# Grouped attention, expert choice and row sending in one stage by sequences, with the q*k products on VectorE

**Profile.** The page is one execution under the profiler, slowest core; times in us unless marked ns, Lnnn a source line. Parts: engine busy times, 40 slices in busy tenths (PEclk is TensorE's granted clock), DMA queues, the critical chain, the costliest instruction groups (busy, mean ns, idle before and its releaser), DMA issues. The chain is left out here.

```text
span 2464.5 us, 26679 instructions
## 1 busy us (share of the span) xinstructions
PE 1738.2 (71%) x6288; PEld 972.6 (39%) x6288; DVE 1470.6 (60%) x1862; ACT 1165.4 (47%) x1468; POOL 1568.3 (64%) x1055
## 2 busy tenths in 40 slices
PE   7946886100299456538878878888887888887888
PEld 6845664100188322113433333343343343343344
DVE  4646665500011127796896887887886797878820
ACT  1443442000144146516756757757756757655322
POOL 1238885077400237987978978968977976977710
PEclk9967888555599777769999989999999999998989
DMA  2600000021144124656655655765655655666600
GB/s 68 240 21 1 1 1 0 30 96 46 67 164 161 64 88 164 223 189 212 217 196 192 219 200 186 231 197 192 222 192 169 230 200 182 213 221 209 210 14 9
DMA packets 119099, 353.58 MB, mean 143 GB/s; under 512 B 17057, under 2 KB 33881, under 8 KB 118688
## 3 DMA queue, kind: packets, MB, share of 16 engines
q1 hardware_dynamic: 110752, 336.02, 40.4%
q0 software_dynamic: 8192, 15.89, 2.0%
HBM read 309.63 MB, written 43.12 MB: 143 GB/s over the span
## 5 line engine op out<-in xcount | busy, mean ns | idle before, releaser
L1533 POOL TENSOR_TENSOR m_h<-m_h,m_Cs 128x1024 f32<-128x1024 f32 x256 | 606.6, 2375 | 181.3 <-POOLq L1532 158.1
L1308 DVE TENSOR_TENSOR_SCAN m_h<-m_dA,ps 128x1024 f32<-128x1024 f32 x256 | 585.2, 2286 | 90.0 <-DVEq L1305 71.2
L1593 PE MATMUL ps<-m_h,const 128*128 128x512 f32 x512 | 266.9, 651 | 110.4 <-PEq L1591 110.4
L1296 DVE TENSOR_TENSOR ps<-m_Bs,ps 128x1024 f32<-128x1024 f32 x256 | 313.6, 1225 | 49.0 <-DVEq L1292 41.6
L1145 ACT ACTIVATE m_dA<-m_delta,m_rate 128x1024 f32<-128x1024 f32 x256 | 282.3, 1142 | 58.7 <-ACTq L1142 54.6
L1539 POOL TENSOR_TENSOR m_h<-m_h 128x1024 f32<-128x1024 f32 x128 | 302.8, 2366 | 10.0
L1490 POOL DMA_INDIRECT m_got<-slot_outs,m_slots x128 | 124.1, 970 | 228.7 <-POOLq L1488 188.1
L1673 PE MATMUL ps<-m_hb,wf 128*128 128x512 f32 x448 | 216.2, 634 | 45.0 <-PEq L1580 40.9
L810 DVE COPY e_ye<-ps 128x640 f32<-128x640 f32 x32 | 26.4, 825 | 313.8 <-DVEq L809 313.8
L1673 PE MATMUL ps<-m_ha,wf 128*128 128x512 f32 x448 | 202.1, 602 | 9.7 <-PEq L1580 9.5
L1593 PEld LDWEIGHTS ps<-m_h,const 128*128 128x128 f32 x512 | 101.2, 205 | 256.3 <-issue 256.3
(11 more groups left out here) (238 smaller groups left out, 3041.8 us busy)
## 6 DMA issues: line engine op xcount, KB each, us to landing
m_Bs<-bc_rows SPq DMA_DIRECT2D x256, 512.0 KB, 4.9
m_Cs<-bc_rows SPq DMA_DIRECT2D x256, 512.0 KB, 4.2
slot_rows<-zeros SPq DMA_DIRECT2D x20, 512.0 KB, 15.5
e_xe<-slot_rows SPq DMA_DIRECT2D x16, 640.0 KB, 3.9
slot_outs<-e_ye SPq DMA_DIRECT2D x32, 320.0 KB, 2.1
a_x<-x_dram SPq DMA_DIRECT2D x8, 512.0 KB, 4.5
x_res<-X SPq DMA_DIRECT2D x8, 512.0 KB, 5.6
e_we<-moe_dram SPq DMA_DIRECT2D x16, 256.0 KB, 2.7
```

What stands on the lines that cost most here:

```text
L1296: product = nc.vector.tensor_tensor(dBx, Bs[u % RB][:], dxp, ALU.mult)
L1308: nc.vector.tensor_tensor_scan(h[u % 4][:], dA[u % RA][:], dBx, 0.0, ALU.mult, ALU.add)._wait_ge(v_product, 1).then_inc(v_scan, 1)
L1533: product = nc.gpsimd.tensor_tensor(h[u % 4][:], h[u % 4][:], Cs[u % RB][:], ALU.mult)
L1593: mm = nc.tensor.matmul(acc[:, col[c]], ident, h[u % 4][:, col[c]], start=False, stop=n == NS - 1)
```

**Timings so far.**

| what | value |
|---|---|
| median of 3 runs | 2467.32 us (2465.57 to 2470.83) |
| the profiled execution | 2466.33 us |
| its span | 2464.5 us |
| TensorE busy | 1738.2 us (71%) |
| VectorE busy | 1470.6 us (60%) |
| ScalarE busy | 1165.4 us (47%) |
| GpSimd busy | 1568.3 us (64%) |
| attention stage, first instruction | 154.75 us |
| choice of experts, first instruction | 446.04 us |
| sending of rows, first indirect DMA | 487.83 us |
| experts' stage, first load | 656.38 us |

**Task.**

```python
S_, B_, H_ = hidden_states.shape          # 8, 1024, 128
ln1 = _layernorm(hidden_states, ln1_weight, ln1_bias)
qkv = jnp.einsum('sbh,oh->sbo', ln1, qkv_weight)
...
scores = jnp.einsum('qbhd,kbhd->bhqk', q, k) * scale   # 16 heads of 8, over the 8 sequences
scores = jnp.where(causal, scores, jnp.asarray(-1e+30, dtype))
attn = jax.nn.softmax(scores, axis=-1)
attn_out = jnp.einsum('bhqk,kbhd->qbhd', attn, v).reshape(S_, B_, H_)
hidden_after_attn = hidden_states + jnp.einsum('sbh,oh->sbo', attn_out, proj_weight)
ln2 = _layernorm(hidden_after_attn, ln2_weight, ln2_bias).reshape(-1, H_)
probs = jax.nn.softmax(ln2 @ router_weight.T, axis=-1)
top_p, top_i = jax.lax.top_k(probs, TOP_K)
...
pos = (jnp.cumsum(onehot, axis=0) * onehot).sum(-1) - 1   # place of a token in its expert
keep = pos < cap
buf = buf.at[exp_idx, pos_c].add(ln2[tok] * keep[:, None].astype(dtype))
h1 = jax.nn.gelu(jnp.einsum('ech,efh->ecf', buf, moe_w1))
h2 = jnp.einsum('ecf,ehf->ech', h1, moe_w2)
```

**Change tried.** The three stages become one, which goes by sequences: step s holds the 8 tiles of sequence s, and has the s+1 pairs with the keys up to s; K and V of all sequences are kept in SBUF. All 36 q*k products of a whole sequence (128x1024) are made on VectorE, which reads q from PSUM; ScalarE no longer copies q. The choice of experts is done for each sequence with a running count per expert in SBUF, in operations of 128x128 or 128x256, and the rows of a sequence are sent when their places are known, between GpSimd's other work. Z2, the rows to send, has 5 slots of a sequence in place of 8. The loads of the weights wm and wf move from the first stage into the experts' stage, as their place in SBUF holds K and other tiles until then. Every engine follows a fixed list, in which a name is a step, its sequence and its key or tile (D: a q*k product and its sum; V: a weight*value product; R1, R2: the roots of the norms; RA, RB: the choice; SC: two indirect DMAs).

```diff
-                    sp.dma_start(wm[:], wm_in).then_inc(m_wm, 16)
-                    sp.dma_start(wf[:], wf_in).then_inc(m_wf, 16)
...
-            TENSOR_B = ("AV3.3 AV4.3 AV5.3 AV6.3 AV7.3 T2.4 TA.3 RT.4 PJ.3 T1.0 PQ.0 PK.0 AV0.2 PV.0 AV1.2 AV2.2").split()
-            SCALAR_B = ("QE.2 KE.2 LE.6 VE.2 EX.3 N2.5 ZT2.5 N1.1 ZTa.4 ZT1.1").split()
-            VECTOR_B = ("X.0 AT.4 S1.2 S2.2 S3.2 LM.5 HA.4 S4.2 S5.2 S6.2 S7.2 SM.2 SB.2 LS.5 SS.3 S0.1").split()
-            GPSIMD_B = ("Q1.2 Q2.2 Q3.2 Q4.2 V0.3 Q5.2 Q6.2 V1.3 Q7.2 V2.3 V3.3 V4.3 R1.0 V5.3 R2.4 V6.3 V7.3 Q0.1").split()
...
+            RQ, RV, FT = 3, 3, BANK // P
+            V = pb("V", [P, SEQ, GN])
             z1, zT1, zTa, zT2 = pb("z1", [P, GT, D]), pb("zT1", [P, GN]), pb("zTa", [P, GN]), pb("zT2", [P, GN])
-            pair_at = [sum(GT - k for k in range(s)) for s in range(GT + 1)]
-            Q, K, V = pb("Q", [P, GT, D]), pb("K", [P, GT, D]), pb("V", [P, GT, D], 3)
...
+            VECTOR_C = ("X.0 X.1 X.2 X.3 D.0.0 SM.0 SB.0 D.1.0 SS.0 D.1.1 SM.1 X.4 AT.0 SB.1 D.2.0 D.2.1 D.2.2 SM.2 SS.1 X.5 "
+                        "AT.1 HA.0 SB.2 XF.0 D.3.0 D.3.1 D.3.2 HA.1 D.3.3 SM.3 XF.1 SS.2 X.6 AT.2 LM.0 SB.3 RA.0 SS.3 LM.1 "
+                        "HA.2 AT.3 RB.0 XF.2 RA.1 D.4.0 RB.1 HA.3 LM.2 D.4.1 D.4.2 D.4.3 D.4.4 SM.4 XF.3 X.7 SB.4 RA.2 D.5.0 "
+                        "LM.3 RB.2 D.5.1 D.5.2 D.5.3 D.5.4 SS.4 RA.3 AT.4 D.5.5 RB.3 SM.5 SB.5 D.6.0 HA.4 D.6.1 XF.4 D.6.2 "
+                        "D.6.3 D.6.4 D.6.5 D.6.6 LM.4 SM.6 SS.5 SB.6 AT.5 RA.4 D.7.0 D.7.1 D.7.2 HA.5 RB.4 XF.5 D.7.3 D.7.4 "
+                        "D.7.5 D.7.6 LM.5 D.7.7 SM.7 SS.6 SB.7 AT.6 RA.5 SS.7 HA.6 RB.5 AT.7 XF.6 HA.7 LM.6 XF.7 RA.6 RB.6 "
+                        "LM.7 RA.7 RB.7").split()
+            GPSIMD_C = ("R1.0 R1.1 R1.2 R1.3 V.0.0 R1.4 V.1.0 V.1.1 R1.5 R2.0 V.2.0 V.2.1 V.2.2 R2.1 V.3.0 V.3.1 V.3.2 V.3.3 "
+                        "R2.2 SC.0.0 SC.0.1 SC.0.2 SC.0.3 R1.6 SC.0.4 SC.0.5 SC.0.6 R2.3 SC.0.7 SC.1.0 SC.1.1 SC.1.2 SC.1.3 "
+                        "SC.1.4 SC.1.5 V.4.0 V.4.1 V.4.2 V.4.3 V.4.4 R1.7 SC.1.6 SC.1.7 SC.2.0 SC.2.1 SC.2.2 SC.2.3 SC.2.4 "
+                        "SC.2.5 SC.2.6 SC.2.7 SC.3.0 SC.3.1 V.5.0 V.5.1 V.5.2 R2.4 V.5.3 V.5.4 V.5.5 SC.3.2 SC.3.3 SC.3.4 "
+                        "SC.3.5 SC.3.6 SC.3.7 V.6.0 V.6.1 V.6.2 V.6.3 V.6.4 V.6.5 V.6.6 R2.5 SC.4.0 SC.4.1 SC.4.2 SC.4.3 "
+                        "SC.4.4 SC.4.5 SC.4.6 SC.4.7 V.7.0 V.7.1 V.7.2 V.7.3 V.7.4 V.7.5 V.7.6 V.7.7 R2.6 SC.5.0 SC.5.1 "
+                        "SC.5.2 SC.5.3 SC.5.4 SC.5.5 SC.5.6 R2.7 SC.5.7 SC.6.0 SC.6.1 SC.6.2 SC.6.3 SC.6.4 SC.6.5 SC.6.6 "
+                        "SC.6.7 SC.7.0 SC.7.1 SC.7.2 SC.7.3 SC.7.4 SC.7.5 SC.7.6 SC.7.7").split()
...
+            K = wmf[:, 0:SEQ * GN].rearrange("p (s n) -> p s n", s=SEQ)
...
+                    for s in range(SEQ):
+                        sp.wait_ge(c_XF, s + 1)
+                        sp.dma_start(x_res[:, s * GT:(s + 1) * GT, :], X[:, s * GT:(s + 1) * GT, :]).then_inc(d_kept, 16)
...
-                            nc.gpsimd.tensor_tensor(rows(qk, s), Q[:, s:, :], K[:, s:s + 1, :].to_broadcast([P, GT - s, D]),
-                                                    ALU.mult).then_inc(b_pr, 1)
...
+                        elif what == "V":
+                            n = ORDER_V.index((what, s, k))
+                            g.wait_ge(c_EX, s + 1)
+                            g.wait_ge(c_VE, k + 1)
+                            if n >= RV:
+                                g.wait_ge(c_AV, n - RV + 1)
+                            nc.gpsimd.tensor_tensor(by_head(av[n % RV][:]), per_head(attn[s % 2][:, k, :]), by_head(V[:, k, :]),
+                                                    ALU.mult).then_inc(c_V, 1)
...
+                        elif what == "SC":
+                            t, n = s * GT + k, 2 * s + k // FT
+                            if k == 0:
+                                g.wait_ge(c_RB, s + 1)
+                                g.wait_ge(c_N2, s + 1)
+                            if k % FT == 0 and n >= 4:
+                                g.wait_ge(d_sent[n % 4], 16 * 2 * FT * (n // 4))
+                            for c in range(2):
+                                nc.gpsimd.indirect_dma_start(
+                                    slot_rows, bass.IndirectOffsetOnAxis(ap=to_row[:, t, c:c + 1], axis=0),
+                                    Z2[:, t % (ZS * GT), :], None, bounds_check=SLOTS - 1, oob_is_err=False).then_inc(d_sent[n % 4], 16)
+                    for r in range(4):
...
+                        elif what == "D":
+                            v.wait_ge(c_PQ, s + 1)
+                            if f"QE.{s}" in SCALAR_C:
+                                v.wait_ge(c_QE, count(SCALAR_C, "QE", s))
+                            v.wait_ge(c_KE, k + 1)
+                            n = [x for x in DOTS if x[0] == "D"].index((what, s, k))
+                            own(nc.vector.tensor_tensor(qd[n % 2][:], pair[PAIR_OF[f"PQ.{s}"]], K[:, k, :], ALU.mult))
+                            if LAST_D[s] == (what, s, k):
+                                v.sem_inc(c_free[PAIR_OF[f"PQ.{s}"]], 1)
+                            last = sums(qd[n % 2][:], s, k)
+                            if LAST_DOT[s] == (what, s, k):
+                                own(last)
...
+                            v.wait_ge(c_LE, s + 1)
...
+                            for c in range(2):
+                                top = pk[:, c, s * GT:(s + 1) * GT]
+                                own(nc.vector.tensor_reduce(top, lg[:], AX, ALU.max))
+                                own(nc.vector.tensor_tensor(largest, lg[:], per_tile(top), ALU.is_equal))
+                                own(nc.vector.scalar_tensor_tensor(out=largest, in0=largest, scalar=-float(EXP), in1=iota, op0=ALU.mult, op1=ALU.add))
+                                own(nc.vector.tensor_reduce(first_of[:], largest, AX, ALU.min))
+                                own(nc.vector.tensor_tensor(hot[:, c], numbers[:, None, :].to_broadcast([P, GT, EXP]), per_tile(first_of), ALU.is_equal))
+                                if c == 0:
+                                    own(nc.vector.scalar_tensor_tensor(out=lg[:], in0=hot[:, 0], scalar=-4.0, in1=lg[:], op0=ALU.mult, op1=ALU.add))
+                            if s:
+                                v.wait_ge(c_PL, s)
+                            own(nc.vector.scalar_tensor_tensor(out=marked[:, :, 1:].rearrange("p e t -> p t e"), in0=lg[:], scalar=0.0,
+                                                               in1=hot[:, 1], op0=ALU.is_lt, op1=ALU.add))
+                            own(nc.vector.tensor_tensor_scan(earlier[:].rearrange("p e t -> p (e t)"), run_on[:].rearrange("p e t -> p (e t)"),
+                                                             marked[:].rearrange("p e t -> p (e t)"), 0.0, ALU.mult, ALU.add))
+                            v.sem_inc(c_RA, 1)
+                            own(nc.vector.tensor_copy(marked[:, :, 0:1], earlier[:, :, GT:]))
+                        elif what == "RB":
+                            v.wait_ge(c_PL, s + 1)
+                            at = placed.rearrange("p (e t) -> p e t", t=GT)
+                            own(nc.vector.tensor_tensor(over, at, ends[:, :, None].to_broadcast([P, EXP, GT]), ALU.is_ge))
+                            own(nc.vector.scalar_tensor_tensor(out=place[:], in0=over, scalar=PAST, in1=at, op0=ALU.mult, op1=ALU.add))
+                            own(nc.vector.tensor_tensor(chosen, hot, place[:].rearrange("p e t -> p t e")[:, None].to_broadcast([P, 2, GT, EXP]),
+                                                        ALU.mult))
+                            rows = rowf[:, :, s * GT:(s + 1) * GT]
+                            own(nc.vector.tensor_reduce(rows, chosen, AX, ALU.add))
+                            own(nc.vector.tensor_copy(to_row[:, s * GT:(s + 1) * GT, :].rearrange("p t k -> p k t"), rows))
+                            v.sem_inc(c_RB, 1)
+                    own(nc.vector.tensor_scalar(keep, rowf[:], PAST, None, ALU.is_lt))
+                    own(nc.vector.tensor_tensor(gates.rearrange("p t k -> p k t"), pk[:], keep, ALU.mult))
+                    own(nc.vector.tensor_tensor(rowf[:], rowf[:], keep, ALU.mult))
+                    own(nc.vector.tensor_copy(from_row[:].rearrange("p t k -> p k t"), rowf[:]))
+                    v.sem_inc(c_last, 1)
...
+                            pe.wait_ge(c_RA, s + 1)
+                            if s:
+                                pe.wait_ge(c_RB, s)
+                            at = placed.rearrange("p (e t) -> p e t", t=GT)
+                            nc.tensor.matmul(at, const[:, CONST["before"]], marked[:, :, 1:], start=True, stop=False)
+                            nc.tensor.matmul(at, ones, earlier[:, :, 0:GT], start=False, stop=True).then_inc(c_PL, 1)
...
+                        if first:
```

(166 more changed lines are left out.)

289 lines of the change are left out of this document (95 added, 194 removed), and 5 rows, old and new, of the table TENSOR_C.

**Estimate beforehand.** VectorE was taken as the longest engine: 290 us work, 70 us waits, 20 us last sends and 6 us landing made about 385 us for 502 us; 117 us saved, 2 us given back, so 2352 us, range 2312 to 2398 us.

**Outcome.** Change in run time: -4.5%.

The changed kernel takes 2357.81 us (median of 4 runs, 2356.99 to 2358.82) against 2467.96 us before: a ratio of 0.9554, 95% interval 0.9539 to 0.9569, so 110 us less. The merged stage accounts for it.

A forecast was written before the change was run, and what follows sets the result against it.

The forecast's parts named there:

- a merged stage of about 385 us: Attention through choice and sends, up to the experts' first load: about 385 us in place of 502 us, saving 117 us.
- 2 us given back: Experts' stage: the weights now loaded there may give 2 us back; the later stages stay.
- GpSimd's terms: GpSimd in the merged stage: 164 us of sends, about 75 us weighted values, roots some 44 us; about 283 us.
- the weighted values: GpSimd's weighted-value products in the merged stage: about 75 us.
- The strongest way to end slower: Sends and GpSimd's products beside busy VectorE delay each other: 2.25 us per send, about 2475 us; slower overall 0.04.
- Two terms of VectorE: VectorE in the merged stage: an estimated 290 us of work, and some 70 us in which it waits.
- the choice's small operations: VectorE's choice of experts: some 24 operations of 0.29 us, gaps 0.15 us, for each sequence; near 85 us.
- norms, softmax, residuals and evictions: VectorE's remaining work in the merged stage: about 107 us.
- The products and their sums: VectorE: 36 q*k products from PSUM at 1.22 us and as many sums at the same price; near 98 us.
- The tail: End of the merged stage, after the last choice: 16 sends, 20 us, and some 6 us of landing and barrier.

**Why the prediction held, and which of its terms did not.**

**The main cause.** The kernel became 110 us faster because the sending of rows, 164 us in which GpSimd had worked alone, now runs while attention and choice of later sequences run. With all sends put back behind the attention, and otherwise only more room for the rows to send, the kernel took 2449.45 us, and 91.6 of the 110 us were gone. Moving the q*k products from GpSimd to VectorE is the second part, and works mostly through the first: with the products back on GpSimd the kernel took 2409.33 us, 51.5 us more, but where the sends stood last the same move was worth only 19.6 us. With both undone in the merged stage it took 2469.08 us, 1.001 of before. Merging the stages therefore gained nothing by itself that could be measured, in the order of work tried; it is what lets the sends be hidden.

**The sum.** The prediction was 2352 us: a merged stage of about 385 us in place of 502 us, 117 us saved, and 2 us given back. Measured were 387.6 us in place of 501.6 us, an experts' stage that begins 114.7 us earlier, and about 5.6 us given back behind it. The time, 2357.81 us, lies in the range. Of what was given back, 3.1 us fall in the experts' stage, which now also loads the later layers' weights; that those loads are the reason was not tried. The other 2.5 us fall in stages that the change does not touch.

**GpSimd's terms held.** Sends were taken at 1.28 us each and cost 1.32 us with their issue gaps; the weighted values took 70.0 us against about 75 us. The strongest way to end slower, that sends beside a busy VectorE take 2.25 us, did not happen. With q copied to SBUF sends were held, though not nearly so much: 1026 ns in the mean without the gap, in place of 984 ns, and 1.89 us at the longest.

**Two terms of VectorE were wrong, and cancelled.** Its work was put at 290 us and its waits at 70 us, together 360 us up to the last choice. It took 357.6 us up to VectorE's end, but with only 28 us of waits for other engines, and so with 330 us of work and gaps. That the time came within 6 us of the forecast is in part luck: two terms missed by some 40 us each, in opposite directions. On the side of the work the step that failed is pricing the choice's small operations at 0.29 us each. That price came from an operation that reads PSUM; in the kernel before, a scaling of the same size with both inputs in SBUF took 665 ns in the mean. 27 of the missing 40 us are operations that stood still: a scaling of 128x128 elements took 13.36 us once, from the start of seven GpSimd products to their end, where its plain price is 0.29 us. Operations of the same size with one input in PSUM, or with one input only, kept their plain price of 0.29 to 0.38 us beside such products. A copy of 16 elements, with one input in SBUF, did not: it took up to 1.90 us, in place of 0.18 us, and no run shows what sets it apart. Putting the second input of the choice's operations in PSUM, with a sum over one element in place of that copy, took this away and made the kernel 24.5 us faster than the change, at 2333.31 us; the stage became 20.9 us shorter. Of the other 13 us some 3 lie in the rest of the choice (in all about 115 us with its gaps, where 85 us were forecast) and some 9 in norms, softmax, residuals and evictions (about 116 us for 107 us). The products and their sums were right, at about 97 us for 98 us.

The Trainium skill, "SBUF — State Buffer", section "Who interferes with whom", says that a VectorE instruction with two SBUF inputs contends with a GpSimd instruction that reads SBUF, and that one with at most one SBUF input, outside its two-port modes, does not. The trace agrees: beside such products the scaling with both inputs in SBUF took 0.78 and 13.36 us, and operations of the same size with one input in PSUM kept 0.29 us. By that rule the q*k products profit from q in PSUM; with q copied to SBUF they did stretch, from 43.9 to 56.8 us in all, but the kernel took 2359.81 us, not told apart from 2357.81 us, and the stage ended only 4.2 us later, as the choice's operations were then held 12.2 us less. That the two nearly cancel is luck of this order of work.

**The tail.** The prediction had 16 sends and some 6 us after the last choice, 26 us. From VectorE's end it was 30 us, but the path was another: GpSimd waited 6.62 us for the choice of sequence 6 and then had 32 sends to issue without a further wait, the last of them at 536.14 us. The rows of the last sequence were written 7.2 us before GpSimd came to them, so the last choice was not on the path.

**What to carry to other kernels.**

A long stage in which one engine works alone is worth hiding first; then see which work must leave that engine so that the stage fits in, as the two gains belong together (51.5 us beside hidden sends, 19.6 us without). When two engines newly run side by side, look at the largest duration of each small operation, not at its mean or at the list of waits: a stall inside an instruction counts as busy. Price an operation from a row that reads its inputs from the same place (0.29 us with one input in PSUM, 0.67 us in the mean with both in SBUF, both in the kernel before). Where the queue behind such operations sets the end, moving one of two SBUF inputs to PSUM can be enough.

**What the runs showed of the hardware.**

A VectorE operation with both inputs in SBUF that begins beside a GpSimd product can be held for more than that product: one stood for 13.36 us, through seven products of some 1.93 us each that followed without a gap. In another place of the same trace a running count of 0.46 us took 5.68 us: it stood through three products and ended 0.18 us into the fourth, ahead of which GpSimd had a gap of some 0.15 us. But it is not always so. In a run of five products without a gap the scaling took 0.78 us and two comparisons took 1.40 and 1.55 us, and each ended 0.15 to 0.16 us after the end of one product. What decides between the two stays open.

The indirect DMAs of GpSimd stretched little that ran beside them: in the changed kernel one comparison took 0.35 us in place of 0.30 us, and the other operations of the choice kept their plain price. GpSimd is held in turn by a VectorE operation with both inputs in SBUF: with q copied to SBUF its sends went from 984 to 1026 ns in the mean, with 1.89 us at the longest, and its weighted-value products from 1976 to 2131 ns.
